# Second attention of a four-layer stack: queries from X itself, bias times deviation by diagonal matrices, inverse deviation in the exponential

### What is the reference?

```python
def _layernorm(x, axis=-1, eps=1e-05):
    m = jnp.mean(x, axis=axis, keepdims=True)
    v = jnp.var(x, axis=axis, keepdims=True)
    return (x - m) / jnp.sqrt(v + eps)

# second layer; queries = layernorm(x), keys = values = ctx
q = (queries @ Wq + bq).reshape(B, L, H, -1)
k = (keys @ Wk + bk).reshape(B, S, H, -1)
v = (values @ Wv + bv).reshape(B, S, H, -1)
E = q.shape[-1]
scale = 1.0 / jnp.sqrt(jnp.float32(E))
scores = jnp.einsum('blhe,bshe->bhls', q, k)
A = jax.nn.softmax(scale * scores, axis=-1)
V = jnp.einsum('bhls,bshd->blhd', A, v)
out = V.reshape(B, L, -1)
return out @ Wo + bo
```

### Which lines change?

The second attention no longer reads Z. TensorE transposes X as soon as a half of it is updated. WQ1 becomes centre x WQ1 x 1/4 (one product and one copy, ahead of time), which subtracts the mean up to sign as the centring matrix has it and scales. The bias, which must now be multiplied by the deviation of each row because the inverse deviation comes only later, is added inside the accumulation: for each batch a product of a matrix BQ, made of the bias, with a diagonal matrix that holds the deviations (eight ScalarE copies of the identity with a scale, eight more products on TensorE). GpSimd takes the deviation too (power 1/2) before the inverse. The exponential takes the inverse deviation as its scale. VectorE's eight normalisations go. The keys of the fourth layer's attention are computed and copied out before the first feed-forward's last products instead of behind them, the second half of its values is computed between the transposes and the queries, and several groups of `keep_busy` go.

```diff
@@ -74,7 +74,7 @@
 H3 = Heads(16, 1)
 
 UPDATES = [2, 2, H1.units, B, 2, 2, H3.units, 3]
-PLAIN = (0, 6)
+PLAIN = (0, 2, 6)
 XR = [sum(UPDATES[:l]) for l in range(9)]
 ZTN = {0: 0, 2: 2, 4: 4, 5: 6, 6: 8}
 
@@ -196,7 +196,9 @@
         WV1 = sb("WV1", [P, P])
         WO1 = sb("WO1", [P, P])
         bq1 = sb("bq1", [P, 1])
-        bq1s = sb("bq1s", [P, 1])
+        BQ = SG[:, 3584:3584 + P]
+        DSTD = [SG[:, 3072:3584].rearrange("p (b t) -> p b t", b=HB),
+                HQ[:, 2816:3328].rearrange("p (b t) -> p b t", b=HB)]
         bk1 = sb("bk1", [P, 1])
         bv1 = sb("bv1", [P, 1])
         bo1 = sb("bo1", [P, P])
...
@@ -621,20 +626,25 @@
             eng.wait_ge(s_wf0_code, 2)
             v.tensor_tensor(diag[:, :], ident[:, :], wd0s[:, 0:1].to_broadcast([P, P]), ALU.mult).then_inc(s_diag, 1)
             block_keys(H1, KT1, KB1, hmask1, s_kb1, 2)
-            rsqrt(2, 0)
-            rsqrt(2, 1)
-
-            def add_bias(row, gate, normalised):
+            for g in range(2):
+                b = slice(g * HB, (g + 1) * HB)
+                eng.wait_ge(s_ln_aggr, HB * (4 + g + 1))
+                step(v.tensor_scalar(veps[:, b], meanvar[:, b, 1], EPS, None, ALU.add))
+                settle()
+                v.tensor_tensor(dtiny[:, b], veps[:, b], plus_half[:, b], ALU.pow).then_inc(s_std, 1)
+                v.tensor_tensor(rstd[:, b], veps[:, b], minus_half[:, b], ALU.pow).then_inc(s_rstd, 1)
+
+            def add_bias(row, gate, name, count):
 
                 step(v.tensor_tensor(row[:, :], row[:, :], tg[:, gate:gate + 1].to_broadcast([P, P]), ALU.mult))
                 settle()
-                eng.wait_ge(s_z_ready, normalised)
+                eng.wait_ge(name, count)
                 v.tensor_tensor(X[:, :, :], X[:, :, :], row[:, :].unsqueeze(1).to_broadcast([P, B, P]),
                                 ALU.add).then_inc(s_x_biased, 1)
 
             eng.wait_ge(s_ld_a1, 128)
             eng.wait_ge(s_gates_act, 1)
-            add_bias(bo1, 1, z_count(2, 1))
+            add_bias(bo1, 1, s_zt_psum, ZTN[2] + 2)
 
 
             def blocks(t):
...
@@ -870,6 +880,15 @@
             eng.wait_ge(s_v_psum, 3)
             evac(V3[:, 0:HB, :, 0:H3.e].rearrange("p b h e -> p (b h) e"),
                  OB[1][0:S, :].rearrange("p (k e) -> p k e", e=H3.e), s_v)
+            def third_keys(g):
+                eng.wait_ge(s_kt_psum, g + 3)
+                evac(half(KT3, g), SBK[g][:, 0:HB * S].rearrange("p (b s) -> p b s", s=S), s_kt)
+
+            third_keys(0)
+            eng.wait_ge(s_wq_psum, 1)
+            act(WQ1[:, :], TB[0][:, 0:P], ACT.Copy, scale=float(H1.e) ** -0.5).then_inc(s_wq, 1)
+            act(BQ, TB[0][:, P:2 * P], ACT.Copy, scale=float(H1.e) ** -0.5).then_inc(s_wq, 1)
+            third_keys(1)
             for n in range(5):
                 r = I0C[n % 3]
                 eng.wait_ge(s_code8, 2 + n + 1)
@@ -878,14 +897,7 @@
                 eng.wait_ge(s_wf1_psum, k + 1)
                 evac(WF1T[:, 4 * k:4 * k + 4, :],
                      (TBb[0], TBb[1], SBK2b)[k][:, 0:HT].rearrange("p (b d) -> p b d", d=P), s_wf1t)
-            for g in range(2):
-                eng.wait_ge(s_kt_psum, g + 3)
-                evac(half(KT3, g), SBK[g][:, 0:HB * S].rearrange("p (b s) -> p b s", s=S), s_kt)
-            eng.wait_ge(s_v_psum, 4)
-            evac(V3[:, HB:B, :, 0:H3.e].rearrange("p b h e -> p (b h) e"),
-                 SBK[3][0:S, :].rearrange("p (k e) -> p k e", e=H3.e), s_v)
             nc.scalar.preload_act_table(ACT.Exp)
-            act(bq1s[:, :], bq1[:, :], ACT.Copy, scale=float(H1.e) ** -0.5).then_inc(s_act_step, 1)
 
 
             def less_mean(l, g, batches=None):
@@ -894,7 +906,7 @@
                     act(Z[:, b, :], X[:, b, :], ACT.Identity, scale=-1.0,
                         bias=meanvar[:, b, 0:1]).then_inc(s_z_ready, 1)
 
-            def attention(l, hd, qscale, qbias, obias, units_before, early=None, between=None, behind=None):
+            def attention(l, hd, qscale, obias, units_before, early=None, between=None, behind=None):
                 def inputs(g):
                     eng.wait_ge(s_zt_psum, ZTN[l] + g + 1)
                     evac(half(ZT, g), cols((TB[0] if l == 2 else SBK[0], OB[1])[g]), s_zt)
@@ -902,31 +914,39 @@
                 def queries(g):
                     eng.wait_ge(s_qt_psum, 2 * (l // 4) + g + 1)
                     src = cols((TB[0] if l == 2 else SBK[1], OB[1])[g])
-                    if qbias is not None:
-                        eng.wait_ge(s_act_step, 1)
-                        act(half(QT, g), src, ACT.Identity, bias=qbias, scale=qscale).then_inc(s_qt, 1)
+                    if l == 2:
+                        evac(half(QT, g), src, s_qt)
                     else:
                         act(half(QT, g), src, ACT.Copy, scale=qscale).then_inc(s_qt, 1)
 
+                def deviations(g):
+                    eng.wait_ge(s_std, g + 1)
+                    for i in range(HB):
+                        act(DSTD[g][:, i, :], ident[:, :], ACT.Copy,
+                            scale=dtiny[:, g * HB + i:g * HB + i + 1]).then_inc(s_dstd, 1)
+
                 inputs(0)
+                if l == 2:
+                    eng.wait_ge(s_v_psum, 4)
+                    evac(V3[:, HB:B, :, 0:H3.e].rearrange("p b h e -> p (b h) e"),
+                         SBK[3][0:S, :].rearrange("p (k e) -> p k e", e=H3.e), s_v)
+                    deviations(0)
                 queries(0)
                 if l == 2:
                     inputs(1)
+                    deviations(1)
                 else:
                     behind()
 
                 for k in range(hd.units + 2):
                     n = units_before + k
                     if k < hd.units:
-                        if l == 6:
-                            eng.wait_ge(s_rstd, 2 * l + k // HB + 1)
+                        eng.wait_ge(s_rstd, 2 * l + k * hd.ub // HB + 1)
                         for i in range(2):
+                            b = k * hd.ub + i * (hd.ub - 1)
                             eng.wait_ge(s_a_sub, 2 * n + i + 1)
                             part = SP[:, k % 2, hd.piece_at(i):hd.piece_at(i) + PIECE]
-                            if l == 6:
-                                act(part, part, ACT.Exp, scale=rstd[:, k:k + 1]).then_inc(s_a_exp, 1)
-                            else:
-                                act(part, part, ACT.Exp).then_inc(s_a_exp, 1)
+                            act(part, part, ACT.Exp, scale=rstd[:, b:b + 1]).then_inc(s_a_exp, 1)
                     if k == 0 and l == 2:
                         queries(1)
                     if k == 1 and l == 2:
@@ -961,7 +981,7 @@
             def silu_table():
                 nc.scalar.preload_act_table(ACT.Silu)
 
-            attention(2, H1, float(H1.e) ** -0.5, bq1s[:, 0:1], bv1[:, 0:1], 0, early_f1, silu_table)
+            attention(2, H1, None, bv1[:, 0:1], 0, early_f1, silu_table)
 
 
             def z_codes_transposed(g):
@@ -1076,7 +1096,7 @@
             h2_transposed(range(4, 6))
 
 
-            attention(6, H3, float(H3.e) ** -0.5, None, None, H1.units,
+            attention(6, H3, float(H3.e) ** -0.5, None, H1.units,
                       behind=lambda: h2_transposed(range(6, 8)))
 
 
@@ -1300,8 +1320,6 @@
                          wd0row[:, :].unsqueeze(1).to_broadcast([P, HB, P]), ALU.mult, ALU.mult))
                 settle()
                 tt(half(X, g), half(TMP, g), half(X, g), ALU.add).then_inc(s_x_ready, 1)
-                if g == 1:
-                    normalise(2, 0)
                 stats_of(2, g, XR[1] + g + 1)
 
 
@@ -1383,7 +1401,6 @@
 
             eng.wait_ge(s_ld_f2, 80)
             step(absmax(w2a, WF2[:, :, :]))
-            normalise(2, 1)
 
             def weights_between(u):
                 if u == 0:
@@ -1888,8 +1905,8 @@
                    start=True, stop=True).then_inc(s_ct2_psum, 1)
 
 
-            def keys(wk):
-                for g in range(2):
+            def keys(wk, batches):
+                for g in batches:
                     mm(SBK[g][:, 0:HB * S], wk, half(CT, g).rearrange("p b s -> p (b s)"),
                        start=True, stop=True).then_inc(s_kt_psum, 1)
 
@@ -1974,9 +1991,16 @@
             last.then_inc(s_winr_psum, 1)
             eng.wait_ge(s_v, 2)
             values_of(W3T[:, 2, :], OB[1], 0)
-            keep_busy(3, TB[0])
+            eng.wait_ge(s_kt, 2)
+            eng.wait_ge(s_winr, 1)
+            keys(W3T[:, 1, :], (0,))
             global_max(1)
-            keep_busy(3, SBK[2])
+            mm(TB[0][:, 0:P], centre[:, :], WQ1[:, :], start=True, stop=True)
+            mm(TB[0][:, P:2 * P], bq1[:, 0:1].to_broadcast([P, P]), ident[:, :], start=True,
+               stop=True).then_inc(s_wq_psum, 1)
+            eng.wait_ge(s_h_ready, 6)
+            keys(W3T[:, 1, :], (1,))
+            eng.wait_ge(s_wq, 2)
             eng.wait_ge(s_wf1_code, 1)
             eng.wait_ge(s_wf0t, 4)
```

(40 more changed lines are left out.)

### What does the profiler show before the change?

The page is one execution under the profiler, slowest core; times in us unless marked ns, Lnnn a source line. Parts: engine busy times, 40 slices in busy tenths (PEclk is TensorE's granted clock), DMA queues, the critical chain, the costliest instruction groups (busy, mean ns, idle before and its releaser), DMA issues. The chain is left out here.

```text
span 246.2 us, 4033 instructions
## 1 busy us (share of the span) xinstructions
PE 209.8 (85%) x1426; PEld 148.8 (60%) x1426; DVE 187.0 (76%) x504; ACT 136.5 (55%) x257; POOL 73.0 (30%) x100
## 2 busy tenths in 40 slices
PE   6978797897999776888899788779999999987895
PEld 3664455654987523544597567656587788743375
DVE  3388999989773789994668879959987794566782
ACT  6567696748366574942424643454756665332740
POOL 5053150254699494025004412223100020050000
PEclk9999999999599999999999999999999999999999
DMA  6466303222120000000000000000000000000002
GB/s 163 117 172 156 84 1 30 28 16 16 14 13 8 0 0 0 0 3 0 1 3 0 1 3 0 0 0 3 0 0 4 0 3 0 0 3 0 0 0 85
DMA packets 25874, 5.69 MB, mean 23 GB/s; under 512 B 17806, under 2 KB 25599, under 8 KB 25855
## 3 DMA queue, kind: packets, MB, share of 16 engines
q1 hardware_dynamic: 25855, 5.45, 11.5%
HBM read 4.23 MB, written 0.52 MB: 19 GB/s over the span
## 5 line engine op out<-in xcount | busy, mean ns | idle before, releaser
L1805 PE MATMUL SB<-identb 128*128 128x512 bf16 x131 | 33.8, 379 | 1.6 <-ACT H L1089 0.9
L2082 PEld LDWEIGHTS OB<-VC,HQ 128*128 128x128 f32 x240 | 29.9, 203 | 2.1 <-ACT HQ L719 1.2
L2082 PE MATMUL OB<-VC,HQ 128*128 128x81 f32 (+2 forms) x240 | 30.7, 286 | 0.2
L589 POOL TENSOR_SCALAR veps<-meanvar 128x4 f32<-128x4 f32 x12 | 3.5, 293 | 91.6 <-DVE meanvar L1128 91.6
L719 ACT ACTIVATE HQ<-TB 128x512 f32<-128x512 f32 (+1 forms) x36 | 18.8, 526 | 20.5 <-PE TB L2056 20.0
L1343 DVE TENSOR_REDUCE mxu<-SB 128x8 f32<-128x616 f32 x24 | 18.0, 792 | 7.8 <-PE SB L2043 7.8
L1805 PEld LDWEIGHTS SB<-identb 128*128 128x128 bf16 x131 | 12.4, 99 | 11.9 <-issue 2.5
L2056 PE MATMUL TB<-ident,SP 128*128 128x128 f32 x120 | 18.3, 288 | 1.3
L1349 DVE TENSOR_TENSOR SP<-SB,mxu 128x616 f32<-128x616 f32 x24 | 17.9, 789 | 0.0
L1123 DVE TENSOR_REDUCE hm<-H 128x1 f32<-128x512 f32 (+1 forms) x22 | 15.1, 686 | 3.2 <-ACT H L1089 2.7
L2056 PEld LDWEIGHTS TB<-ident,SP 128*128 128x128 f32 x120 | 14.3, 149 | 4.1 <-issue 3.9
(11 more groups left out here) (386 smaller groups left out, 513.0 us busy)
## 6 DMA issues: line engine op xcount, KB each, us to landing
X<-in_x SPq DMA_DIRECT2D x2, 256.0 KB, 3.6
C<-in_ctx SPq DMA_DIRECT2D x2, 154.0 KB
WF<-in_L_ffn_w_gate SPq DMA_DIRECT2D x2, 128.0 KB, 2.4
WF<-in_L_ffn_w_up SPq DMA_DIRECT2D x2, 128.0 KB, 2.3
WF<-in_L_ffn_w_gate SPq DMA_DIRECT2D x1, 256.0 KB, 2.7
WF<-in_L_ffn_w_up SPq DMA_DIRECT2D x1, 256.0 KB, 3.3
WF<-in_L_ffn_w_down SPq DMA_DIRECT2D x1, 256.0 KB, 3.9
WIN<-in_L_ffn_W_in SPq DMA_DIRECT2D x1, 256.0 KB
```

The source lines that it names most:

```text
L1805: mm(bank_[:, :], identb[:, :], identb[:, :].unsqueeze(1).to_broadcast([P, 4, P]), start=True, stop=True)
L2082: last = mm(copies_of(hd, i, at, k), PTT[:, u % 2, i * hd.ch + c, :], vc[:, u * hd.ub + i, c, 0:k].unsqueeze(1).to_broadcast([P, hd.copies ...
```

### What were the times without the change?

| | |
|---|---|
| median of three runs | 248.17 us |
| profiled execution, its time | 248.03 us |
| profiled execution, its span | 246.2 us |
| TensorE busy | 209.8 us (85%) |
| VectorE busy | 187.0 us (76%) |
| ScalarE busy | 136.5 us (55%) |
| GpSimd busy | 73.0 us (30%) |

### Did it help?

Run time went down by 0.58%.

The changed kernel takes 246.81 us (median of six runs, 246.58 to 247.34) against 248.27 us for the kernel before in the same comparison: ratio 0.9942, 95% interval 0.9931 to 0.9954, so 1.46 us faster. The profiled execution took 246.58 us with a span of 244.8 us.

What follows compares the result with a forecast made beforehand. One chain through all engines was taken to bound the second attention's start. Of 1.6 us gained at the first scores, 1.1 us goes to the second half's bias products; about 0.5 us survives: likeliest 247.6 us, range 245.0 to 249.2 us.

Steps and rivals of the forecast that it cites:

- The first scores: Start of the second attention: scores start near 51.5 us instead of 53.08 us, a gain of 1.6 us.
- What is paid back on TensorE: First to second scores: second half's bias products add 1.1 us; second scores move from 57.03 to about 56.5 us.
- The exponentials: Second attention: the scale in the exponential adds perhaps 0.1 us to each, mostly off the path.
- The keys: Around the second attention: earlier keys and values replace fillers or fit into gaps; no gain given.
- The half-clock stretch: Behind the lull before the third scores: most likely remains; were it to go, some 3 us would come back.
- The rival: Ahead of these scores: less filler and waits for diagonals open a second half-clock stretch, about 3 us, 250.5 us; slower 0.22.

### Why was the prediction right, and where its steps were not?

The direction and the range (245.0 to 249.2 us) held; the forecast of 247.6 us was 0.8 us too high, because one term was mis-sized and the gate behind it was not seen. Distances below are counted from the start of VectorE's addition that completes the first half of X, the last step ahead of the change.

**Main cause.** The kernel went from 248.27 to 246.81 us. Most of this gain of 1.46 us comes through GpSimd. The second attention's second unit gets its scores 1.33 us sooner, because TensorE transposes X itself and no longer waits for statistics, deviation and normalisation; behind them on ScalarE comes, once the unit's exponentials are done, a step that a chain of GpSimd weight work waits for; GpSimd then works for 18.25 us without a pause, and the deviation at its end releases VectorE near 80 us. That release came at 36.71 to 36.73 us in three traces of the kernel before and at 35.55 to 35.58 us in three of the changed one: 1.15 us of the 1.46 us. Taking the GpSimd steps for this deviation and its inverse earlier, with nothing else changed, moved the release to 33.69 us and the reciprocal behind it by 1.29 us, which shows that it was GpSimd that held it. The lead then lasts: 65.4 us after X's addition, ahead of the third layer's attention, it is still 1.1 to 1.2 us. Opening this gate further did not shorten the timed executions (246.79 us): GpSimd's postponed work then stretched a VectorE step behind it from 0.43 to 1.15 us. So that the 1.15 us reach the end is read from the traces; no run shows it by itself.

**The rest is a balance.** Behind that point three things differ, and no run isolated them. Two of the three traces of the kernel before lose 0.96 and 0.78 us to a half-clock stretch near 108 us, which the first trace of before and the changed kernel don't have. The new queries lose 0.3 us again 83 to 87 us after X's addition, cause open. And X's addition itself starts anywhere from 44.26 to 45.03 us in the kernel before (44.40 to 44.66 us in the changed one). From X's addition to the end of the span the kernel before took 201.2, 202.1 and 201.9 us and the changed one 200.4, 200.3 and 200.3 us. So the same difference of 1.4 us between spans is made up, roughly, of 1.15 us of release, 0.6 us of earlier arrival and a loss of 0.3 us in the first pair of traces, and of 1.15 us of release, 0.8 us of half clock, a loss of 0.3 us and an arrival 0.2 us later in the third pair. That the total is so near the 1.33 us at the second scores is in part chance.

**The first scores.** Forecast 1.6 us sooner, measured 2.05 us. The order was as forecast: transpose of X, table load, copy, query product, bias products. I had laid the pieces end to end where they overlap: the query product started 2.88 us after X's addition, where I had it at 3.6 us, and the four bias products began at 48.34 us, while ScalarE was still making diagonals until 49.16 us, where I had them start only about when the last diagonal was done. They ended 5.31 us after X's addition, not 5.8 us.

**What is paid back on TensorE: the mis-sized term.** I charged another 1.1 us for the second half's bias products between the first and second scores, so that 0.5 us would survive. The distance between the scores grew from 3.95 us to 4.67 us, by 0.72 us: the four products take 1.05 us in the trace, but they begin at 53.44 us, inside the query product that starts at 52.49 us and is drawn 1.11 us long, and so add less than their length. 1.33 us survived. Leaving all bias products out took only 0.38 us off this distance (4.29 us), as the second scores then waited for VectorE's differences. That the bias costs real time on this path was right: with its products and diagonals left out of the changed kernel the second scores came 1.80 us sooner, though the kernel as a whole took 246.58 us and so hardly gained. A VectorE step that ran into GpSimd's pass over X left only 0.71 us of the 1.80 us at GpSimd's chain, and the lead of 0.92 us that stood ahead of the third layer's attention was lost in a half-clock stretch at 106.6 us.

**The exponentials.** With the inverse deviation as their scale I forecast about 0.1 us more for each; they went from 0.71 to 0.80 us. The Trainium skill, "ScalarE: Activation LUTs", section "What ACT_TABLE_LOAD costs", gives about 93 ns for each per-partition pointer operand; the trace agrees, with 709 and 801 ns on average. "Mostly off the path" was wrong for two of them: the ScalarE step that releases GpSimd stands behind the second unit's pair, and of the 1.33 us at the second scores 1.14 us are left at that step (16.00 against 17.14 us after X's addition).

**The keys.** The prediction let the earlier keys and values replace fillers or fill gaps, and gave them no gain. Alone they have none: the kernel before with only the keys moved took 247.97 us against 248.19 us, an interval that includes no difference. But the new queries need them early. With the keys put back into the changed kernel it took 248.93 us against 248.02 us for the kernel before, and its second scores came 12.09 us after X's addition, against 10.67 us with the keys early. Before the change the normalisation hid the keys' products and copies; once X is read directly they are what the transposes wait for. Up to the release they cost the whole lead: it came 36.97 us after X's addition, against 36.72 us before the change and 35.58 us with the keys early. But not all of the 0.9 us of slowdown is the keys': about 0.6 us went in a half-clock stretch at 139.6 us. What the groups of fillers that went were worth no run shows.

**The half-clock stretch.** I expected the half-clock stretch behind the lull before the third scores to remain, and it did, at 3.4 us instead of 6.8 us. That its going would bring back 3 us was wrong. In a second trace of the kernel before TensorE had full clock from 61 to 69 us, and that execution took 248.19 us against 248.03 us: of 2.54 us that the full clock won on the way, 0.13 us was left behind GpSimd's release (37.02 against 37.15 us), and half-clock stretches came later.

**The rival.** My way to a slower time was that less filler and new waits of TensorE open a second half-clock stretch of 3 us. A second one did stand in all three traces of the changed kernel, at 84 us, but it isn't the change's doing alone: two of three traces of the kernel before have one of 6.8 us at the same place. Nor did it cost 3 us. Between the first traces of the two kernels, ScalarE's copy of the codes just ahead of it is 1.94 us earlier (83.42 against 85.36 us), VectorE's first product in it 1.52 us (86.06 against 87.58 us) and a reciprocal 4 us on 1.27 us (89.97 against 91.24 us), so it took up to 0.7 us; a later product, 93.33 against 95.07 us, is 1.74 us earlier again, so 0.2 us was left.

### What carries over to other kernels?

Before pricing a shorter chain, look for the engine that is busy without a pause beside it and see what starts and ends its work: here a queue of 18 us on GpSimd set both how much of the gain came through and that 2.5 us won by the clock were worth 0.1 us. Two moves can be worth nothing alone and something together, when each removes one of two things that hold the same step; a reordering that measured as no gain should be tried again after the neighbouring wait has gone. Compare traces from the last mark ahead of the change, not from the start of the span, and take more than one of each kernel: here 0.63 us of a 1.4 us difference belonged to the executions, and three traces of one kernel needed 201.2, 202.1 and 201.9 us from that mark to the end.

### What did the runs show of the hardware?

- In its first microseconds TensorE runs slower for a time that differs between executions of one kernel. Timelines of the kernel before, first and second trace, four transposes of the context:

```profile
5.58 0.72 PE L1820 MATMUL TB<-ident,C 77*128 77x77 f32 x4
```

```profile
5.42 0.43 PE L1820 MATMUL TB<-ident,C 77*128 77x77 f32 x4
```

  The same work takes 0.72 or 0.43 us, and X's addition 39 us later starts at 45.03 or 44.26 us. The granted clock of the window from 5 to 8 us reads 1.00 in both, but the record of the clock in these traces begins only at 7.01 and 5.19 us, so the figure says nothing of the time before. Over all eleven traces X's addition goes with where that record begins, from 5.17 us (addition at 44.29 us) to 8.28 us (45.46 us). The Trainium skill, "TensorE: Matmul & The Clock Gate", Part 1, says of the slow start that it is "run-variable"; these two traces agree.
- A VectorE step can be stretched by a GpSimd pass over SBUF. The rounding of 128x512 values to bf16 took 0.43 us with GpSimd idle, 1.15 us when GpSimd's 1.04 us multiplication (then 1.58 us) overlapped it, and a step on 128x70 values 1.34 us instead of 0.27 us beside a 2.36 us pass. The Trainium skill, "SBUF — State Buffer", section "SBUF: two separate sides", calls the port pair that the two engines share an exclusive lock for certain VectorE operations, so that one blocks until the other is done; the second case, which ended with the pass (55.05 and 54.99 us), agrees, while the rounding ended 0.3 us behind its pass (82.28 and 81.99 us).
- Half-clock stretches move, come and go with less than a microsecond of shift, far behind it. The unchanged kernel before had one at 61.6 us in one execution, and with X 0.77 us earlier none there but others at 83.7, 107.6 and 158.8 us; both took 248.0 to 248.2 us. What a stretch costs depends on whether TensorE holds the path there: 6.8 us of it at 61.6 us left a delay of 0.13 us, 3.4 us at 107.6 us one of 0.9 us.
